# DLRM tower: nine and a half tables looked up instead of five and three halves, copied straight into the gram operand, loads of 112 + 13 partitions, tile by tile

**Profile.** The page is one execution under the profiler, slowest core; times in us unless marked ns, Lnnn a source line. Parts: engine busy times, 40 slices in busy tenths (PEclk is TensorE's granted clock), DMA queues, the critical chain, the costliest instruction groups (busy, mean ns, idle before and its releaser), DMA issues.

```text
span 137.8 us, 1924 instructions
## 1 busy us (share of the span) xinstructions
PE 109.1 (79%) x712; PEld 96.8 (70%) x712; DVE 68.0 (49%) x146; ACT 57.6 (42%) x90; POOL 81.0 (59%) x86
## 2 busy tenths in 40 slices
PE   5903897489958349669899999599999599994794
PEld 5802666367746239669889799499899498993792
DVE  1082929376490501736832149964145842368331
ACT  0073151619360871363481436537345853362001
POOL 3787877887777877787877787787777000000000
PEclk9985569977999755777999999999999999999689
DMA  3895547646468484442121222121122000000000
GB/s 53 186 236 177 193 157 219 204 160 182 151 204 246 148 249 148 159 138 62 40 59 40 57 57 61 39 57 56 39 62 57 19 5 0 0 0 0 0 5 1
DMA packets 7104, 13.52 MB, mean 98 GB/s; under 512 B 2191, under 2 KB 3215, under 8 KB 7095
## 3 DMA queue, kind: packets, MB, share of 16 engines
q1 hardware_dynamic: 4598, 8.28, 19.9%
q0 software_dynamic: 2496, 5.12, 13.9%
HBM read 13.39 MB, written 0.00 MB: 97 GB/s over the span
## 4 chain that ended last, share of the span: by engine, by line
PE 39%; DMA 20%; POOL 16%; DVE 12%; issue 7%; ACT 3%; SPq 0%; DVEq 0%
POOL rows L286 16%; PE gram_ps L337 14%; DMA look_sb<-tbl 14%; PE gram_ps L364 10%; DMA rows<-tbl,ids_sb 4%; DVE gram_sb L226 4%; PE look_ps L307 4%; PE pair_ps L376 3%; PE look_ps L376 3%; ACT gram_sb L226 2%; PE turn_ps L320 2%; DVE one_hot L432 2%; DVE look_lo L441 2%; DVE dots_pad L462 2%; DMA ids_sb<-ids 1%
## 5 line engine op out<-in xcount | busy, mean ns | idle before, releaser
L286 POOL DMA_INDIRECT rows<-tbl,ids_sb x78 | 80.2, 1028 | 25.1 <-issue 22.6
L337 PE MATMUL gram_ps<-feats 128*128 128x108 f32 x256 | 34.6, 302 | 4.6 <-ACT gram_sb L226 2.3
L337 PEld LDWEIGHTS gram_ps<-feats 128*128 128x128 f32 x256 | 33.7, 217 | 5.9 <-issue 4.7
L226 DVE COPY gram_sb<-gram_ps 32x216 f32<-32x216 f32 x32 | 16.6, 519 | 20.6 <-PE gram_ps L337 20.2
L432 DVE TENSOR_SCALAR one_hot<-look_ids_sb,row_of 125x512 fp32r<-125x512 int32 (+1 forms) x59 | 21.5, 434 | 5.6 <-DMA look_ids_sb<-look_ids 5.4
L226 ACT COPY gram_sb<-gram_ps 32x216 f32<-32x216 f32 x32 | 16.9, 528 | 16.8 <-PE gram_ps L337 16.6
L307 PE MATMUL look_ps<-one_hot,look_hi 125*128 125x512 f32 (+1 forms) x48 | 18.1, 397 | 4.3 <-ACT early L533 3.7
L513 ACT CAST look_hi<-look_sb 125x1024 fp32r<-125x1024 f32 x8 | 8.4, 1046 | 27.1 <-DMA look_sb<-tbl 27.1
L441 DVE TENSOR_TENSOR look_lo<-look_sb,look_hi 125x1024 fp32r<-125x1024 f32 x8 | 9.8, 1225 | 16.7 <-ACT look_hi L513 16.6
L307 PE MATMUL look_ps<-one_hot,look_lo 125*128 125x512 f32 (+1 forms) x48 | 17.4, 382 | 0.0
L307 PEld LDWEIGHTS look_ps<-one_hot,look_hi 125*128 125x128 f32 x48 | 10.5, 218 | 6.5 <-issue 5.1
(11 more groups left out here) (40 smaller groups left out, 80.7 us busy)
## 6 DMA issues: line engine op xcount, KB each, us to landing
look_sb<-tbl SPq DMA_DIRECT2D x8, 500.0 KB
look_ids_sb<-look_ids SPq DMA_DIRECT2D x8, 256.0 KB, 15.2
rows<-tbl,ids_sb POOLq DMA_INDIRECT x78, 5.3
wp_sb<-w_pairs SPq DMA_DIRECT2D x2, 256.0 KB
w_sb<-w SPq DMA_DIRECT2D x1, 512.0 KB
dense_sb<-dense SPq DMA_DIRECT2D x1, 256.0 KB, 10.5
wd_sb<-w_dense_a SPq DMA_DIRECT2D x1, 256.0 KB, 9.4
wd_sb<-w_dense_b SPq DMA_DIRECT2D x1, 256.0 KB, 17.1
```

The source lines that it names most:

```text
L226: return copy(dst, src)
L286: nc.gpsimd.indirect_dma_start(out=rows[:, t % 2, f - EARLY, :], out_offset=None, in_=tables[f], in_offset=bass.IndirectOffsetOnAxis(ap=id ...
L337: last = nc.tensor.matmul(dst.rearrange("p (s c) -> p s c", s=SPG), feats[:, q, :, :].rearrange("p s c -> p (s c)"), feats[:, q, :, 0:SLOT ...
```

**Starting point.**

| | before |
|---|---|
| time, median of 3 (lowest to highest) | 140.49 us (140.23 to 141.41) |
| span of the profiled execution, first to last instruction | 137.8 us |
| TensorE busy | 109.1 us (79%) |
| VectorE busy | 68.0 us (49%) |
| ScalarE busy | 57.6 us (42%) |
| GpSimd busy | 81.0 us (59%) |
| mean granted clock of TensorE | 0.889 |
| moved by DMA | 13.52 MB |

**Task.**

```python
e = stack([tbl_f[ids[:, f]] for f in range(26)], axis=1)      # [512, 26, 128]
sd = einsum('bfd,bd->bf', e, dense)                            # with the dense features: 26 dots
ss = einsum('bfd,bgd->bfg', e, e)[:, iu, ju]                   # 325 pairs of features
h = concatenate([dense, sd, ss, dense], axis=1)
h = maximum(h @ W_top1 + b_top1, 0)                            # 607 -> 512
h = maximum(h @ W_top2 + b_top2, 0)                            # 512 -> 256
y = h @ W_top3                                                 # 256 -> 1
```

**Patch.**

- Nine tables are looked up for all samples ahead of tile 0, and one more for tiles 2 and 3 alone, between tiles 1 and 2. The gathers fall from 21, 21, 18 and 18 features per tile to 17, 17, 16 and 16.
- A table's load is two DMAs, one of 112 partitions and one of 13. Three tables can be in flight or in use instead of five; the rings of high parts, low parts and one-hot matrices have two slots instead of three. Ids are loaded for the samples that need them.
- `early` and the copies that placed it are gone. `feats` holds all four tiles, and each looked-up table and each batch of transposes is copied from one of three PSUM banks straight into it, by ScalarE, in one list of places (`START`, then `FILL`).
- In a lookup the eight high parts come first and the low parts behind them; the one-hot matrices are signalled in two halves.
- Layer 1 accumulates in these free banks and no longer in those of the gram; both halves of layer 2's result are kept by ScalarE.
- The tiles follow each other; `JOINED` is empty. One-hot matrices of the tenth table are made behind tile 1's last copy.

```diff
-EARLY = 5
-LATE = 3
-LATE_FROM = 2
-LATE_AT = ((0, 1), (0, 3), (1, 1))
-LOOKUPS = EARLY + LATE
-RING = 3
-HOTS = 3
-LOADED = 5
-AHEAD = ((1, 1, 1, 1, 2), (1, 1, 1, 1, 1), (1, 1, 1, 1, 1))
+LOOK_FROM = (0,) * 9 + (2,)
+LOOKUPS = len(LOOK_FROM)
+FIRST = LOOK_FROM.count(0)
+RING = 2
+HOTS = 2
+LOADED = 3
...
-GAP_CHUNKS = (4, 4)
+FREE_BANKS = 3
+DENSE, LOOK, TURN = "dense", "look", "turn"
+START = ((DENSE,), (LOOK, 0), (LOOK, 1), (TURN, 0, 0), (LOOK, 2), (TURN, 0, 1), (LOOK, 3), (TURN, 0, 2), (LOOK, 4),
+         (TURN, 0, 3), (TURN, 0, 4), (LOOK, 5), (LOOK, 6), (TURN, 1, 0), (LOOK, 7), (TURN, 1, 1), (LOOK, 8), (TURN, 1, 2))
+FILL = {(0, "gram"): ((TURN, 1, 3), (TURN, 1, 4)), (0, "l2"): ((TURN, 2, 0),),
+        (1, "pairs"): ((TURN, 2, 1),), (1, "l2"): ((TURN, 2, 2),), (1, "end"): ((LOOK, 9), (TURN, 2, 3)),
+        (2, "gram"): ((TURN, 3, 0),), (2, "l2"): ((TURN, 3, 1),), (2, "end"): ((TURN, 3, 2), (TURN, 3, 3))}
+JOINED = ()
+PLACES = START + tuple(what for at in sorted(FILL, key=lambda at: (at[0], ("gram", "pairs", "l1", "l2", "end").index(at[1])))
+                       for what in FILL[at])
...
+    WIDE = LP // 16 * 16
+    HALF = LC // 2
...
-        early = sb("early", [P, 1 + L, B])
+        dense_t = sb("dense_t", [P, B])
         rows = sb("rows", [P, 2, F, D])
-        feats = sb("feats", [P, GROUPS, SPG, PAD])
+        feats = sb("feats", [P, TILES, GROUPS, SPG, PAD])
...
-        turn_ps = psum("turn_ps", [P, 2, BATCH, P])
         gram_ps = psum("gram_ps", [P, 2 * UNIT // GPB, BANK])
         pair_ps = psum("pair_ps", [P, BANK])
-        look_ps = psum("look_ps", [P, BANK])
+        free_ps = psum("free_ps", [P, FREE_BANKS, BANK])
         def h1_ps(c):
-            return gram_ps[:, c, 0:P]
+            return free_ps[:, c % 2, c // 2 * P:(c // 2 + 1) * P]
         def h2_ps(m):
-            return (pair_ps if m == 0 else look_ps)[:, 0:P]
-        assert C1 == 2 * UNIT // GPB and C2 == 2
-        y_ps = pair_ps[0:1, P:2 * P]
+            return pair_ps[:, 3 * P:4 * P] if m == 0 else free_ps[:, 0, 2 * P:3 * P]
+        assert C1 == 4 and C2 == 2
+        y_ps = free_ps[0:1, 1, 2 * P:3 * P]
...
+        def free_bank(n):
+            return n % FREE_BANKS if n < len(START) else FREE_BANKS - 1
+        def samples_of(i):
+            return slice(LOOK_FROM[i] * P, B)
...
-                sp.dma_start(look_ids_sb[:, i, :], look_ids[i].partition_broadcast(P)).then_inc(look_ids_loaded[i], 16)
-                if i == EARLY + 1:
-                    sp.wait_ge(gathered[F - 1], 16)
+                sp.dma_start(look_ids_sb[:, i, samples_of(i)], look_ids[i, samples_of(i)].partition_broadcast(P)
+                             ).then_inc(look_ids_loaded[i], 16)
                 if i >= LOADED:
                     sp.wait_ge(lo_made, i - LOADED + 1)
-                sp.dma_start(look_sb[:, i % LOADED, :, :].rearrange("p k d -> p (k d)"),
-                             tables[i].rearrange("(p k) d -> p (k d)", k=LC)).then_inc(look_loaded[i], 16)
+                table = tables[i].rearrange("(p k) d -> p (k d)", k=LC)
+                for a, b in ((0, WIDE), (WIDE, LP)):
+                    sp.dma_start(look_sb[a:b, i % LOADED, :, :].rearrange("p k d -> p (k d)"), table[a:b, :]
+                                 ).then_inc(look_loaded[i], 16)
                 if i == 0:
                     sp.dma_start(dense_sb[:], dense.rearrange("(t p) d -> p t d", p=P)).then_inc(dense_loaded, 16)
...
+                if i == 5:
+                    for j, (a, b) in enumerate(PAIR_TILES):
+                        sp.dma_start(wp_sb[0:b - a, j, :], w_pairs[a:b, :]).then_inc(weights_loaded, 16)
+                    sp.dma_start(w2_sb[:], w2.rearrange("(c p) n -> p c n", p=P)).then_inc(weights_loaded, 16)
...
+            def claim(n):
+                if n >= len(START):
+                    pe.wait_ge(kept, n)
+                elif n >= FREE_BANKS:
+                    pe.wait_ge(kept, n - FREE_BANKS + 1)
             def look_up(i):
-                pe.wait_ge(hot_made, i + 1)
-                if i < EARLY:
-                    pe.wait_ge(last_hot_made, i + 1)
-                pe.wait_ge(lo_made, i + 1)
-                if i >= EARLY:
-                    pe.wait_ge(look_kept, i)
-                elif i >= 2:
-                    pe.wait_ge(look_kept, i - 1)
-                for k in range(LC):
-                    for part in (look_hi, look_lo):
+                claim(place(LOOK, i))
+                pe.wait_ge(hi_made, i + 1)
+                for part, made in ((look_hi, hi_made), (look_lo, lo_made)):
+                    if part is look_lo:
+                        pe.wait_ge(lo_made, i + 1)
+                    for k in range(LC):
+                        if part is look_hi and k == 0:
+                            pe.wait_ge(hot_made, 2 * i + 1)
+                        if part is look_hi and k == HALF:
+                            pe.wait_ge(hot_made, 2 * i + 2)
+                        if part is look_hi and k == LC - 1 and i < FIRST:
+                            pe.wait_ge(last_hot_made, i + 1)
                         last = nc.tensor.matmul(look_bank(i), part[:, i % RING, k, :],
-                                                one_hot[:, i % HOTS, k, look_samples(i)],
+                                                one_hot[:, i % HOTS, k, samples_of(i)],
                                                 start=(k == 0 and part is look_hi),
                                                 stop=(k == LC - 1 and part is look_lo))
-                last.then_inc(looked, 1)
+                last.then_inc(filled, 1)
...
+            def gram(t, units):
+                pe.wait_ge(kept, 1 + max(n for n, what in enumerate(PLACES) if what[:2] == (TURN, t)))
+                if LOOK_FROM.count(t):
+                    pe.wait_ge(kept, 1 + max(place(LOOK, i) for i in range(L) if LOOK_FROM[i] == t))
+                for u in units:
+                    if t * UNITS + u >= 2:
...
+            def layer1_dense(t):
+                if t == 0:
+                    pe.wait_ge(kept, len(START))
+                    pe.wait_ge(wd_summed, 1)
+                else:
+                    pe.wait_ge(y_kept, t)
+                for c in range(C1):
+                    nc.tensor.matmul(h1_ps(c), wd_sum[:, c * P:(c + 1) * P], dense_t[:, t * P:(t + 1) * P],
+                                     start=c < 2, stop=False, skip_group_check=True)
...
+            turn_dense()
+            fill(START)
             for t in range(TILES):
-                last = nc.tensor.transpose(turn_ps[:, 1, t, :], dense_sb[:, t, :], ident[:])
-            last.then_inc(dense_turned, 1)
-            for i in range(EARLY):
-                look_up(i)
-                if i == 0:
-                    pe.wait_ge(dense_kept, 1)
-                for j in first_turned_after(i):
-                    turn(0, j)
-            for t in range(TILES):
-                gram(t)
-                if t == 0:
-                    pe.wait_ge(wd_summed, 1)
-                layer1_dense(t, 0)
-                ahead(t, 0)
-                layer1_dense(t, 1)
-                for step, do in enumerate((turn_pairs, layer1_pairs, layer2, layer3)):
-                    ahead(t, 1 + step)
-                    do(t)
-                ahead(t, 5)
+                if t - 1 not in JOINED:
+                    gram(t, range(UNITS))
+                fill(FILL.get((t, "gram"), ()))
+                layer1_dense(t)
+                if t in JOINED:
+                    gram(t + 1, range(0, 2))
+                turn_pairs(t)
+                fill(FILL.get((t, "pairs"), ()))
+                if t in JOINED:
+                    gram(t + 1, range(2, UNITS))
+                layer1_pairs(t)
+                fill(FILL.get((t, "l1"), ()))
+                layer2(t)
+                fill(FILL.get((t, "l2"), ()))
+                layer3(t)
+                fill(FILL.get((t, "end"), ()))
...
+            def make_hot(i):
+                dve.wait_ge(look_ids_loaded[i], 16)
+                if i >= HOTS:
+                    dve.wait_ge(filled, place(LOOK, i - HOTS) + 1)
+                chunks = LC - 1 if i < FIRST else LC
+                for k in range(chunks):
+                    last = nc.vector.tensor_scalar(one_hot[:, i % HOTS, k, samples_of(i)],
+                                                   look_ids_sb[0:LP, i, samples_of(i)],
                                                    row_of[:, k:k + 1], None, ALU.is_equal)
-                if chunks[-1] == (LC - 2 if i < EARLY else LC - 1):
-                    last.then_inc(hot_made, 1)
+                    if k in (HALF - 1, chunks - 1):
+                        last.then_inc(hot_made, 1)
...
+            for i in range(FIRST):
+                make_hot(i)
                 make_lo(i)
...
+                keep_y(t)
+                for i in range(FIRST, L):
+                    if LOOK_FROM[i] == t + 1:
+                        make_hot(i)
```

(197 more changed lines are left out.)

95 lines of the change are left out of this document (41 added, 54 removed).

**Forecast.** It took VectorE to bound the start, with the first gram at 51; tiles, fills and slow clock 79.0, store 1.6 and span-to-time 2.7 gave 134.3, taken as 135.5 us for contention, range 131 to 141.5.

**Effect.** Run time went up by 7.8%.

The time went from 140.82 us (140.23 to 141.41, four executions) to 152.12 us (151.24 to 153.78): a ratio of 1.078, 95% interval 1.071 to 1.084. The change is slower. The span went from 137.8 to 150.1 us, with 81% instead of 79% of it TensorE busy, a mean granted clock of 0.875 instead of 0.889, and 14.15 MB moved instead of 13.52.

What follows compares the result with a forecast made beforehand.

Steps and rivals of the forecast that it cites:

- Each table's load used few DMA engines, and splitting it mends that: Start: 5.84 us cast cadence fits five engines for 125 partitions; 112 spread evenly give about 4.15 us per table.
- The forecast's slower case: Start: loads keep their cadence, first gram near 66, time 149.3 us; chance of slower 0.11.
- Start bound by VectorE, first gram at 51: Start: VectorE 2.86 + 1.23, about 4.15 us per table; nine tables end near 45, last lookup near 49.
- Contention: Whole kernel: the summed 134.3 us was taken as 135.5 for contention.
- Tile 0 no longer waits for tables ahead of its copies out of PSUM: Tile 0: casts waiting for tables ahead of its draws go; tiles 0 and 1 took 48.4 us before.
- Four plain tiles of 17.3 us each, with the low clock counted once: All tiles: tile 2's 17.85 us, 17.3 without loose transposes; four are 69.2, plus 1.5 for the last tile's slow clock.
- Exposed fills of 6.2 and 1.6 us: Between tiles: fills add 0.5, 1.6 and, between tiles 1 and 2, about 6.2 (one_hot 2.4, look_lo 1.2 included).
- the last term: End of the sum: 2.7 us between span and time, beside the store's 1.6.

**Why the prediction was wrong.**

The forecast was 135.5 us, faster; the change measured 152.1 us, about 8% slower than the 140.8 us of the kernel before.

**The main cause.** In the new order nothing fills TensorE's waits for the packed pairs in tiles 1 to 3, and half a table's lookup stands bare between tiles 1 and 2. The bare lookup costs its own time, and behind it and behind each bare wait of 2.5 to 2.9 us TensorE ran at the low clock, 1.2 instead of 2.4 GHz, for a while in the profiled execution. Tiles 1 to 3 take 73.7 us where they took 57.2; that and a start 6.5 us longer outweigh the 10.7 us that tile 0 gained. Filling the waits for the packed pairs with idle transposes alone took the kernel from 152.1 to 146.0 us; gathering the tenth table's slot instead of looking it up took it to 147.1 us. With both, the weight loads moved last and tile 0's late transposes moved behind more lookups, it took 135.7 us.

- **Each table's load used few DMA engines, and splitting it mends that: right.** In the kernel before, the split alone shortened the distance of the casts from 5.84 to 3.45 us, and raised the DMA share from 0.54 to 1.05 in the window from 10 to 20 us. The Trainium skill (DMA: Bandwidth & Descriptors, "Why a DMA increments its semaphore by 16 and not by 1") says that a DMA takes the largest number of engines up to 16 that divides its slowest dimension, five for 125 rows. Both figures agree with that, though no row here counts the engines. The forecast's slower case, loads that keep their old cadence and a time of 149.3 us, did not come about; that it lies near the measured 152.1 is chance. With the split alone the old kernel's median fell from 141.2 to 137.5 us, with ranges that overlap.
- **Start bound by VectorE, first gram at 51: mis-sized by 6.1 us (57.1).** VectorE's 4.15 us per table was the cadence only to 32 us. The DMA engines stood at a share of 1.04 to 1.07 from 10 to 40 us, and GpSimd's issue of a gather stretched from 0.94 us to as much as 2.32. TensorE, in order, waited 4.3 us for tile 0's last gathers, one of which took 8.09 us to land, with lookups behind it. Beside that wait VectorE lacked the ids of the seventh table for 4.5 us, queued behind 1.2 MB of weights that are needed 30 us later. How much the weights cost is not shown: with them moved the first gram came at 55.7 us, but with the start practically unchanged it came at 55.9 and 59.8 in two other runs. With the late transposes moved too it came at 53.3 and 52.8, outside that range. Contention was named in the forecast, but given only 1.2 us.
- **Tile 0 no longer waits for tables ahead of its copies out of PSUM: right.** Tile 0 takes 17.8 us, as forecast, instead of 28.5.
- **Four plain tiles of 17.3 us each, with the low clock counted once (1.5 us, in the last tile): this is the step that failed.** The 17.3 us were read off tile 2 of the kernel before, where work of the next tile fills the waits. In the kernel after the clock falls in each of tiles 1 to 3 (a mean granted clock of 0.84 in each): layer 1 takes 4.49 to 4.57 us for 2.96, and the grams of tiles 2 and 3 take 9.33 and 8.78 us for 7.1. Beyond what was counted that is 7.1 us. With the fillers, which add work, every layer 1 took 2.98 us or less. The Trainium skill (TensorE: Matmul & The Clock Gate, "Part 1: The HAM clock gate") says that the idle state is the low clock and that activity releases it; the fillers agree. The length of a wait does not settle it alone: without the tenth lookup, one execution had the same bare wait of 2.48 us in tile 2 and a layer 1 of 2.98 us behind it.
- **Exposed fills of 6.2 and 1.6 us (work of the next tile that stands bare between two tiles): under-sized.** Between tiles 1 and 2 pass 8.4 us, with part of the lookup at the low clock; in an execution that had the full clock there it was 6.9, and without the lookup 2.2 us. Between tiles 2 and 3 pass 3.2 us, since two batches go through one bank, transpose, copy, transpose, copy.
- **A copy nobody counted: 1.5 us.** VectorE's copy that packs the dots takes 0.92 us in each tile where it took 0.55, although it moves fewer elements.

The tiles came to 91.4 us for the 79.0 forecast, the start to 57.1 for 51. Those 18.5 us, on a sum of 134.3, give 152.8. The 0.7 us above the measured time are the last term: 2.7 us were put between span and time, from the span of one execution and the median of others, and within the profiled execution it is 1.9.

Still open: why the clock fell behind some waits and not behind others of the same length; what the fillers and the missing tenth lookup give together without the changes of the start; and what a kernel with the split loads, tables issued without the wait for gathers, and the old order would take. No run here settles these.

**What to carry to other kernels.**

A stage length read from a profile holds only with the overlap that it was read with: when a new order takes work out of TensorE's waits, count the waits, and then the low clock behind each, tile by tile. When loads become faster, ask what then shares the saturated DMA engines: an in-order engine should not wait for gathers ahead of work that is ready (with the late transposes moved the first gram came at 53.3 us for 57.1). To issue last what is needed last is the other thing to try, but moving the weights alone showed no gain clear of the spread here. Part of a change can be good where the whole is not: the split loads alone brought the old kernel's first gram 7.9 us earlier, so it pays to time the parts. And look at several executions before you trust a shift in one: the first gram moved by 4 us between runs with practically the same start.

**What the runs showed of the hardware.**

- In the kernel after, idle stretches of TensorE of 2.48 and 2.89 us were each followed by the low clock (layer 1 at 4.49 to 4.57 us for 2.96). This is not a rule: with the tenth lookup gone a wait of 2.48 us was followed by 2.98 us, and with the late transposes the clock fell in tile 0 (5.31 us) although transposes broke the wait there, where none fell in the kernel after.
- One program's time followed the clock that it was granted: with late transposes and bare waits 141.8 us at a mean of 0.963, and 149.1 to 151.7 us at 0.884 to 0.897. With the fillers alone four executions still lay 5.2 us apart; with the tenth lookup gone and the start changed as well, 1.7 us.
- GpSimd's issue of one gather of 128 rows took 0.94 us behind the start, at a DMA share of 0.18 to 0.21, and in the start, at a share of 1.05, up to 2.32 us. The landing of one of tile 0's last gathers took 8.09 us in the chain.
- VectorE copied 756 float32 elements per partition in 0.55 us (28 rows of 27 out of rows of 32) and 729 in 0.92 us (27 such rows). The Trainium skill (VectorE: DVE Perf Modes, "What auto-detection actually checks") says that a copy in SBUF runs at twice the speed where the outermost dimensions of both sides are even or equal. That agrees only if the side written, which has no gaps, counts as one run: then it is 28 against 756, both even, and 27 against 729, neither even nor equal. No run here shows how it is counted, and the copy was not tried alone.
